# Second attention layer: fewer gathers of expert rows in GpSimd's first passes, and its part of K and Q ahead of them

### Which function is being tuned?

```python
x = x + tanh(g_xattn[0]) * L0_xattn(layernorm(x), ctx)
x = x + tanh(g_ffn[0])   * L0_ffn(layernorm(x))        # 8 experts, top 2, capacity 80 per sequence
x = x + tanh(g_xattn[1]) * L1_xattn(layernorm(x), ctx) # 16 heads of 16, RoPE, causal, window 128
x = x + tanh(g_ffn[1])   * L1_ffn(layernorm(x))        # 16 experts, top 4, plus a shared one

# L1_xattn
q = apply_rope(proj(query, Wq, bq)) * Dh ** -0.5
k = apply_rope(proj(key, Wk, bk))
v = proj(value, Wv, bv)
probs = softmax(where(mask, neg, q @ k.T))
out = (probs @ v) @ Wo.T + bo
```

### Which lines change?

In passes -3 and -2 GpSimd issues the gathers of one sequence each (4 and 5) in steps 1 to 4, in place of two sequences each (4 to 7) in all eight steps. Sequences 6 and 7 go to pass -1, and every later sequence one pass later than before. In each step the gather now stands behind GpSimd's part of K and Q. VectorE's additions and statistics follow by one pass: none in pass -2, sequences 4 and 5 in pass -1, 6 and 7 in pass 0, and then one sequence a pass up to 15 in pass 8. The factors of group 4 to 7 are computed from step 4 of pass 0 in place of step 2. The number of operations stays as it was.

```diff
-GATHER_AT = {-3: (4, 5), -2: (6, 7), -1: (8,), 0: (9,), 1: (10,), 2: (11,), 3: (12,), 4: (13,), 5: (14,), 6: (15,)}
+GATHER_AT = {-1: (6, 7), 0: (8,), 1: (9,), 2: (10,), 3: (11,), 4: (12,), 5: (13,), 6: (14,), 7: (15,)}
+FIRST_GATHERS = {-3: 4, -2: 5}
 COMBINE_AT = {0: {...},
-              1: {-2: (4, 5), -1: (6, 7), 0: (8,), 1: (9,), 2: (10,), 3: (11,), 4: (12,), 5: (13,), 6: (14,), 7: (15,)}}
+              1: {-1: (4, 5), 0: (6, 7), 1: (8,), 2: (9,), 3: (10,), 4: (11,), 5: (12,), 6: (13,), 7: (14,), 8: (15,)}}
 SCALE_AT = {0: {...},
-            1: {-3: (1, 0, 6), 0: (2, 2, 6), 4: (3, 2, 3), 8: (4, 2, 3)}}
+            1: {-3: (1, 0, 6), 0: (2, 4, 6), 4: (3, 2, 3), 8: (4, 2, 3)}}
...
                         route(i, s)
                         newton(i, s)
-                        if causal_band and i in GATHER_AT:
-                            two = len(GATHER_AT[i]) == 2
-                            if two:
-                                gather(pool, yb, GATHER_AT[i][s // 4], s // 2 % 2, s % 2)
-                            elif s % 2:
-                                gather(pool, yb, GATHER_AT[i][0], s // 4, s // 2 % 2)
                         x3, x2 = 0 <= i + 3 < B, 0 <= i + 2 < B
                         if s == 1 and x2 and causal_band:
                             lower_k(i + 2)
...
                             if s == 7:
                                 sums(i + 3, kf, kr, "krot", "kf")
+                        if causal_band and i in FIRST_GATHERS and 1 <= s <= 4:
+                            gather(pool, yb, FIRST_GATHERS[i], (s - 1) // 2, (s - 1) % 2)
+                        if causal_band and i in GATHER_AT:
+                            two = len(GATHER_AT[i]) == 2
+                            if two:
+                                gather(pool, yb, GATHER_AT[i][s // 4], s // 2 % 2, s % 2)
+                            elif s % 2:
+                                gather(pool, yb, GATHER_AT[i][0], s // 4, s // 2 % 2)
```

### Where does the old version spend its time?

One profiled execution on the slowest core, in us unless ns is written; L12 is line 12 of the kernel. 1 busy time (PEld: TensorE's weight loads), 2 busy tenths in 40 slices (PEclk: granted clock), 3 DMA queues, 4 the chain that ended last, 5 costly groups with the idle time before them and its releaser, 6 DMA issues. The chain is left out here.

```text
span 1812.2 us, 44921 instructions
## 1 busy us (share of the span) xinstructions
PE 1589.7 (88%) x16664; PEld 1233.0 (68%) x16664; DVE 1245.2 (69%) x3643; ACT 995.5 (55%) x1728; POOL 762.7 (42%) x932
## 2 busy tenths in 40 slices
PE   4699999766999999999998578898887689999995
PEld 3355666445888888888887345566554388898863
DVE  4678888835646655655656789988977266857766
ACT  4477877644445544444443256665654358677741
POOL 2155657885501000100013744442465153677754
PEclk8799999976999999999999789999998899999998
DMA  8863334214375455355322433332334356899944
GB/s 294 213 132 73 67 65 78 58 45 120 131 223 180 136 187 175 133 194 175 102 73 85 124 83 83 83 77 57 72 79 124 149 168 215 271 293 298 304 129 126
DMA packets 297707, 257.02 MB, mean 142 GB/s; under 512 B 198048, under 2 KB 270156, under 8 KB 296217
## 3 DMA queue, kind: packets, MB, share of 16 engines
q1 hardware_dynamic: 271256, 168.84, 34.4%
q0 software_dynamic: 26240, 85.32, 14.3%
HBM read 102.98 MB, written 107.74 MB: 116 GB/s over the span
## 5 line engine op out<-in xcount | busy, mean ns | idle before, releaser
L1649 PE MATMUL ps<-m_xT,m_w_halves 128*128 128x256 f16 x3360 | 414.0, 273 | 0.7 <-issue 0.7
L1649 PEld LDWEIGHTS ps<-m_xT,m_w_halves 128*128 128x128 f16 x3360 | 329.6, 98 | 39.9 <-issue 1.0
L1161 ACT ACTIVATE a_probs<-ps 128x1024 f32<-128x1024 f32 (+1 forms) x256 | 234.8, 917 | 165.0 <-PE ps L994 162.7
L1668 PE MATMUL ps<-m_w_halves,m_hiddenT 128*128 128x256 f16 x1680 | 229.2, 273 | 3.6 <-DVE m_hiddenT L1764 3.6
L1725 ACT ACTIVATE m_hiddenT<-m_hidden 128x256 f16<-128x256 f32 x280 | 116.5, 416 | 197.4 <-DVE m_hidden L1761 197.4
L1277 POOL TENSOR_TENSOR a_probs<-a_probs,a_half_above 128x512 f32<-128x512 f32 x128 | 162.1, 1270 | 148.5 <-ACT a_probs L1161 148.0
L1764 DVE TENSOR_TENSOR m_hiddenT<-m_hidden,m_hiddenT 128x256 f16<-128x256 f32 x280 | 119.2, 426 | 135.0 <-ACT m_hiddenT L1725 134.5
L1616 POOL DMA_DIRECT2D expert_out<-m_y x40 | 28.9, 722 | 432.2 <-DVE m_y L1744 429.2
L994 PE MATMUL ps<-a_Q,a_K 32*128 32x256 f16 (+1 forms) x2048 | 146.0, 261 | 67.9 <-DVE a_neg_max L1359 33.0
L1362 DVE TENSOR_REDUCE a_qT<-ps 128x4 f16<-128x1024 f32 x128 | 156.6, 1224 | 48.7 <-PE ps L1005 47.6
L994 PEld LDWEIGHTS ps<-a_Q,a_K 32*128 32x128 f16 x2048 | 82.3, 94 | 150.7 <-issue 63.0
(11 more groups left out here) (320 smaller groups left out, 3022.7 us busy)
## 6 DMA issues: line engine op xcount, KB each, us to landing
routed<-m_zeros POOLq DMA_DIRECT2D x32, 768.0 KB
r_space<-routed SPq DMA_DIRECT2D x48, 512.0 KB, 5.5
routed_out<-m_y SPq DMA_DIRECT2D x48, 512.0 KB
r_w_load<-in_L_w SPq DMA_DIRECT2D x24, 896.0 KB, 7.4
dispatched<-r_xT SPq DMA_DIRECT2D x10, 1024.0 KB, 6.4
expert_out<-m_y POOLq DMA_DIRECT2D x40, 256.0 KB, 2.6
a_ctx_in<-in_ctx SPq DMA_DIRECT2D x32, 256.0 KB, 2.9
m_experts_load<-in_L_experts SPq DMA_DIRECT2D x18, 384.0 KB, 3.5
```

Of the source, the lines that this page charges most:

```text
L1161: A(pr[:, g % 2, 2 * jp:2 * jp + 2, :], SC[:, :, 0:SPAN], ACT.Exp, scale=1.0 / math.sqrt(DH)).then_inc(asem["ex"], 1)
L1649: last = mm(psum[:, v % HB, m * CH:(m + 1) * CH], wh[:, u, ws_, m, d_ * F0 + f_ * P:d_ * F0 + (f_ + 1) * P], xT[:, q % XB, xs_ * KT + d_, ...
L1668: last = mm(psum[:, 4 + 2 * (q % 2) + t, 0:D], hT[:, hs_, f_, t * P:(t + 1) * P], wh[:, u, ws_, 2, f_ * D:(f_ + 1) * D], start=f_ == 0 and ...
```

### How fast was the old version?

| what | value |
|---|---|
| time, median of 3 runs | 1815.67 us (1812.63 to 1818.11) |
| profiled execution, its own time / span | 1814.11 us / 1812.2 us |
| PE busy | 1589.7 us (88%) |
| DVE (VectorE) busy | 1245.2 us (69%) |
| ACT (ScalarE) busy | 995.5 us (55%) |
| POOL (GpSimd) busy | 762.7 us (42%) |
| second attention, 1000 to 1040 us: PE / DVE / POOL busy, of 40 us | 24.4 / 31.4 / 31.4 us |
| 1040 to 1060 us: PE / DVE / POOL busy, of 20 us | 14.00 / 18.17 / 8.85 us |
| 1240 to 1260 us: PE / DVE / POOL busy, of 20 us | 14.56 / 18.20 / 6.24 us |

### What was predicted before the run?

A VectorE, GpSimd, ScalarE chain for Q, then K, was taken to set the pace in the second attention's first 45 us or so. Gain 4.5 less 3.2 given back nets 1.3 us, to 1814.4 us, between 1808.5 and 1819.

### What happened to the run time?

The edit cost 1.3% of the run time.

The changed kernel takes 1837.12 us (median of 8 runs, 1835.63 to 1847.54) against 1814.85 us of the kernel before (median of 10 runs, 1811.63 to 1818.11). The ratio is 1.0132, with a 95% interval of 1.0114 to 1.015: slower by 22 us.

A forecast was written before the change was run, and what follows sets the result against it.

The forecast's parts named there:

- the sum: Second attention: 4.5 us gained in the first passes less 3.2 us given back in passes 0 and 8, net 1.3 us.
- The shorter startup: Start of second attention: earlier GpSimd additions for Q (2.5 us) and K (2 us) start the first maxima about 4.5 us earlier.
- What passes 0 and 8 give back: One sequence's additions and statistics more in each pass, 2.7 us of work, 1.6 us each on the path, 3.2 us together.
- The row that the forecast read for pass 0: Profile row with VectorE busy 18.17 of 20 us, TensorE waiting for it; so most added work lands on the path.
- The stated way to a slower end: Passes 0 and 8: additions collide with GpSimd at 2.52 us a pair, each pass grows 6 us; 1823 us; slower-outcome chance 0.1.

### Why was the prediction wrong?

The prediction was 1814.4 us, between 1808.5 and 1819, with 0.7 for a time within 0.3% of before; the kernel takes 1837.12 us, against 1814.85 us before.

**The main cause, the place of the gathers in each step, was not in the sum.** The argument counted only what moving the gathers behind GpSimd's part of K and Q removes, in the first passes, and never asked when the gathered rows are needed. From pass 0 on, the last gather of a sequence is issued in step 7, and VectorE wants its rows at the start of the next pass. At the end of pass 6, for one, it was issued 1.05 us ahead of GpSimd's addition for K before, and 1.42 us behind the start of that addition after: 2.5 us later against that addition, and its rows landed later by about as much. There was no slack to take this up: in the kernel before VectorE already waited for gathered rows, 0.2 to 1.7 us, in seven of the passes 0 to 7. VectorE runs in order, so its maxima, and TensorE behind them, wait too. With only this order put into the kernel before, and the passes of all gathers and additions left, it took 1835.12 us against 1815.84. With the gathers of pass 0 and later back in front in the changed kernel it took 1818.42 us, 18.7 us less. With them left behind GpSimd's part of K and Q but issued a step earlier it took 1815.04 us.

The traces show two things that came with that cost. VectorE waited 19.0 us for gathered rows in passes 0 to 7 in place of 6.3. TensorE's granted clock over those passes fell from 0.97 to 0.92 of full speed, as these windows of before and after show (busy time of PE, PEld, DVE, ACT and POOL, then the clock):

```profile
1047.29:1222.30 175.01, 153.45 (x1961) 100.71 (x1962) 157.00 (x757) 108.74 (x167) 75.77 (x92) 0.97 0.37 83
```

```profile
1047.96:1243.47 195.51, 161.13 (x1961) 104.66 (x1962) 161.56 (x765) 108.93 (x166) 80.03 (x96) 0.92 0.36 77
```

The same 1961 matrix multiplications were busy 161.1 us in place of 153.5. With the gathers of pass 0 and later in front the clock was 0.98 and the stretch 176.6 us.

At the end of pass 6, before and after, a gather's row on GpSimd is 1.02 us long, and the addition that needs what it gathers started about 2.9 us after the start of that row. The Trainium skill, in "Perfetto Trace Analysis", section "DMA Instruction — SWDGE (GPSIMD)", says that such a row ends when the descriptors have been generated and not when the data has moved; the 1.9 us between the row's end and the addition agree. By the Trainium skill's page "DMA: Bandwidth & Descriptors", section "Anatomy of one DMA — SWDGE (gpsimd) path", a transfer of 128 rows of 1 KB would take an estimated 2.0 + 131072 / 436000 = 2.3 us, below the 2.8 to 3.7 us of the traces. Read so, a gather's place is judged by the start of its row plus some 3 us, and not by the row's end.

**The shorter startup was right in sign, and its size too low.** It was forecast at 4.5 us: 2.5 us for two gathers fewer ahead of the first addition for Q, and 2 us more ahead of the one for K. Measured: 2.5 us at Q, only 1.3 us more at K (3.8 us in all), and yet 6.4 us at the first exponential. With the order alone changed the startup became 1.4 us shorter (46.4 against 47.8), so most of the 6.4 us comes with the gathers and additions moved to later passes; how it splits up behind K was not tried.

**What passes 0 and 8 give back was mis-sized.** It was counted at 1.6 us each, as the part of 2.7 us of added VectorE work that lands on the path. Pass 0 grew from 20.8 to 24.7 us, 3.9 us, and VectorE's busy time in it from 18.3 to 22.1 us: the added work was 3.8 us and not 2.7, and the pass grew by as much. (The row that the forecast read for pass 0, 18.17 of 20 us, starts 7.3 us ahead of the pass.) Pass 8 grew from 25.4 to 38.3 us, 12.9 us. Passes 9 to 14 became 5.0 us shorter, but they were about 2 us shorter also in the runs whose pass 8 was short. The step that failed takes the work added to a pass as the most that it can cost. With only the additions of sequence 15 moved from pass 7 to pass 8 in the kernel before, pass 8 took 28.0 us, and the kernel 1813.49 us against 1816.03, no slower than before. In the changed kernel the moved additions meet the late gather. VectorE's first addition in pass 8 after:

```profile
1248.51 1.78 DVE L785 SCALAR_TENSOR_TENSOR x_res<-r_space,gather_weight,x_res 128x256 f32<-128x256 f32 x2 [2.95 <-DMA r_space<-expert_out,gather_row]
```

TensorE's timeline at the start of pass 8 after, and its windows from there:

```profile
1252.37 0.39 PE L995 MATMUL ps<-a_Q,a_K 32*128 32x256 f16 x2 [4.23 <-DVE a_neg_max L1362]
...
1253.12 3.17 PE L726 MATMUL ps<-r_router,a_rows_xT 128*128 128x16 f32 x14
```

```profile
1243.00:1248.00 5.00, 5.00 (x67) 3.47 (x67) 2.56 (x12) 4.17 (x8) 3.34 (x3) 1.00 0.53 96
1248.00:1253.00 5.00, 0.77 (x13) 0.43 (x12) 4.45 (x14) 0.55 (x1) 1.37 (x1) 0.80 0.43 87
1253.00:1258.00 5.00, 5.00 (x28) 4.51 (x24) 2.98 (x17) 0.81 (x1) 0.00 (x0) 0.50 0.15 31
1258.00:1263.00 5.00, 5.00 (x32) 4.00 (x31) 2.98 (x17) 1.41 (x2) 0.40 (x2) 0.50 0.17 52
1263.00:1268.00 5.00, 5.00 (x41) 3.06 (x42) 0.45 (x2) 0.38 (x2) 0.98 (x6) 0.50 0.13 26
1268.00:1273.00 5.00, 5.00 (x68) 3.54 (x67) 4.91 (x25) 2.57 (x4) 0.08 (x1) 0.99 0.02 3
```

VectorE waits 2.95 us for the gather of sequence 15 and then makes all four additions ahead of its maxima. TensorE stands idle for 4.23 us, its clock falls to 0.50, the lower level of 1.2 GHz, and stays there for about 15 us while it does about half as many instructions per 5 us as before the fall (28 to 41 against 67). With the gathers of pass 0 and later in front the wait was 1.72 us and TensorE idle for 3.1 us, and the pass still took 36.3 us. With only those of pass 7 in front the wait was 1.77 us and the pass 37.3 us. With all a step earlier the wait was 1.16 us and the pass 34.8 us. It was short in three kernels: 28.0 us with the additions in the pass but their gathers in pass 6, so that nothing waited; 26.6 us with neither additions nor wait in the pass; and 26.3 us with the late order but every gather and addition in its pass of before.

So the pass was long only where both the additions of sequence 15 and a wait for its gathers fell into it. The two together are not enough. Pass 4 of the changed kernel also makes all four additions of its sequence at once, behind a wait of 2.62 us, with TensorE idle for 3.79 us. It took 26.2 us against 24.9 before, and the clock was back after some 3 us (an addition, TensorE's next work, and two windows with the clock at 0.70 and 0.96):

```profile
1146.80 2.57 DVE L785 SCALAR_TENSOR_TENSOR x_res<-r_space,gather_weight,x_res 128x256 f32<-128x256 f32 x4 [2.62 <-DMA r_space<-expert_out,gather_row]
```

```profile
1150.53 0.28 PE L995 MATMUL ps<-a_Q,a_K 32*128 32x256 f16 x2 [3.79 <-DVE a_neg_max L1362]
```

```profile
1150.00:1155.00 5.00, 4.47 (x53) 2.73 (x53) 4.90 (x26) 2.22 (x3) 0.95 (x1) 0.70 0.71 172
1155.00:1160.00 5.00, 5.00 (x71) 3.24 (x64) 4.69 (x31) 1.59 (x2) 1.38 (x7) 0.96 0.15 30
```

What follows the idle stretch differs: in pass 8 it is the 32 multiplications for the router (L726), and pass 4 has none. No run varied them, so why the low clock lasts in pass 8 stays open, and so does the point between no wait and one of 1.16 us at which the pass turns long.

**The stated way to a slower end named the wrong mechanism.** It had additions colliding with GpSimd's operations in passes 0 and 8 at 2.52 us a pair, for 1823 us. The additions' busy time in passes 0 to 7 rose only from 17.3 to 20.1 us, and four of the 36 are of the sequence more in pass 0. The eight in pass 0 took 3.5 us together, so there was no collision at 2.52 us a pair. Most of the loss lay in passes 1 to 7, 16.6 us together (170.8 us after, 154.2 before), to which the sum gave nothing.

### What carries over to other kernels?

When an issue is moved behind other work of an in-order engine, count twice: what it no longer delays, and when its data now lands against the first reader. If the trace before already shows that reader waiting for the transfer, here 0.2 to 1.7 us a pass, there is no slack, and a later issue is a longer wait. Take the price from the start of the issue's row to the start of the reader (2.8 to 3.7 us here), and multiply the loss by the number of passes that repeat it. And limit a change meant for the startup to the startup: with the new first passes kept, the gathers of pass 0 and later in front again and pass 8 left free of additions, the kernel was 0.2% faster than before (ratio 0.9978 [0.9966, 0.9991]).

### What did the runs show of the hardware that was not expected?

A wait can come with more time than its length, and with a lower clock of TensorE. With the order alone changed, 15.6 us more of waiting in VectorE (21.9 against 6.3) came with 19.2 us more of time in passes 0 to 7, a granted clock of 0.91 in place of 0.97, and 7 us more of TensorE's busy time for the same 1961 multiplications (160.5 against 153.5). How much of the time is the clock's alone was not separated.

In pass 8 of the changed kernel one idle stretch of 4.23 us was followed by 15 us at half clock, although by the profile TensorE was busy throughout; in pass 4 one of 3.79 us was followed by some 3 us of it. A single idle stretch of 3.18 us later in pass 8, in the run that moved the additions of sequence 15 alone, came with about 7 us of it:

```profile
1248.82 0.40 PE L994 MATMUL ps<-a_Q,a_K 32*128 32x256 f16 x2 [3.18 <-DVE a_neg_max L1359]
```

```profile
1251.00:1253.00 2.00, 2.00 (x25) 0.66 (x19) 2.00 (x6) 0.32 (x1) 1.38 (x5) 0.50 0.32 66
```

In the kernel before, an idle stretch of the same 3.18 us in pass 8 was followed by a clock of 1.00, so the length of a stretch alone doesn't tell what follows it:

```profile
1244.96 0.28 PE L994 MATMUL ps<-a_Q,a_K 32*128 32x256 f16 x2 [3.18 <-DVE a_neg_max L1359]
```

```profile
1245.00:1247.00 2.00, 2.00 (x34) 1.22 (x34) 1.74 (x10) 2.00 (x4) 1.08 (x1) 1.00 0.00 0
1247.00:1249.00 2.00, 1.86 (x24) 1.25 (x23) 2.00 (x6) 1.28 (x4) 1.41 (x6) 1.00 0.31 64
```
